# Moving the input term of a selective scan from GpSimd to VectorE, and issuing one load earlier in the feed-forward stage

**Profiler page.** How to read it: one execution, slowest core, us unless ns; L and a number is a source line. 1 busy time by engine, 2 the same in 40 slices (tenths; PEclk the granted TensorE clock), 3 DMA queues, 4 the chain that set the end, 5 groups by cost and what they waited for, 6 DMA issues and landing times. The chain is left out here.

```text
span 8806.1 us, 63509 instructions; the slowest of 8 cores (8700.4 to 8806.1 us)
## 1 busy us (share of the span) xinstructions
PE 3620.7 (41%) x18720; PEld 1898.7 (22%) x18720; DVE 5864.6 (67%) x2857; ACT 3085.1 (35%) x7223; POOL 3541.6 (40%) x1474
## 2 busy tenths in 40 slices
PE   3342432414142331415133241514320078887887
PEld 2231321203031220303122030302210022222222
DVE  1005998989898998989998898989889500000000
ACT  3323444434343343434434343433443122211222
POOL 0103455655565565544455555656555300000000
PEclk9995765657575665657566575756665587777878
DMA  5962322213132322213232221313220322232232
GB/s 119 155 161 60 105 73 70 84 49 96 44 95 64 89 78 55 89 42 104 59 94 73 59 89 41 103 47 96 77 56 13 61 91 91 86 87 78 91 97 93
DMA packets 591519, 707.71 MB, mean 80 GB/s; under 512 B 421471, under 2 KB 421471, under 8 KB 552272
## 3 DMA queue, kind: packets, MB, share of 16 engines
q1 hardware_dynamic: 561136, 608.48, 22.9%
q0 software_dynamic: 30048, 95.17, 6.4%
HBM read 707.33 MB, written 71.84 MB: 88 GB/s over the span
## 5 line engine op out<-in xcount | busy, mean ns | idle before, releaser
L556 POOL TENSOR_TENSOR dbx<-vv,brep 128x4096 bf16<-128x4096 bf16 x256 | 2339.5, 9139 | 1073.2 <-ACT dA L750 678.9
L810 DVE TENSOR_TENSOR_SCAN hc<-dA,dbx 128x2048 bf16<-128x2048 f16 x256 | 1917.9, 7492 | 624.3 <-POOLq L577 582.6
L750 ACT ACTIVATE dA<-delta,a_sb 128x256 f16<-128x256 f32 x4096 | 1662.0, 494 | 1694.2 <-DVE hc L812 1663.8
L812 DVE TENSOR_TENSOR_SCAN hc<-dA,dbx 128x2048 bf16<-128x2048 f16 x256 | 1668.8, 6519 | 0.0
L627 PE MATMUL ps_xz<-xT,w1s_r 128*128 128x256 bf16 x8192 | 1065.1, 294 | 435.9 <-ACT xc L704 275.7
L384 PE MATMUL ps_wo<-wout_r,ybuf 128*128 128x512 bf16 x1024 | 369.5, 504 | 1553.2 <-DVE ybuf L837 1425.2
L565 POOL TENSOR_TENSOR fixb<-dA,scar 128x16 f32<-128x16 f16 x224 | 467.5, 2087 | 1284.4 <-DVE scar L817 1278.1
L627 PEld LDWEIGHTS ps_xz<-xT,w1s_r 128*128 128x128 bf16 x8192 | 839.1, 105 | 634.2 <-issue 466.3
L612 PE MATMUL ps_tr<-ident,x_bf 128*128 128x128 bf16 x256 | 68.1, 266 | 1709.2 <-ACT xT L689 1662.1
L643 PE MATMUL ps_xz<-xT,win_r 128*128 128x256 bf16 x2048 | 413.0, 380 | 700.5 <-ACT zsil L712 521.2
L823 DVE TENSOR_TENSOR hc<-hc,crep 128x4096 bf16<-128x4096 bf16 x256 | 592.5, 2315 | 24.5 <-issue 1.2
(11 more groups left out here) (115 smaller groups left out, 4408.5 us busy)
## 6 DMA issues: line engine op xcount, KB each, us to landing
w1s_r<-win1s_scr SPq DMA_DIRECT2D x256, 1024.0 KB, 5.2
w_r<-w2T_scr SPq DMA_DIRECT2D x512, 256.0 KB, 3.1
win_r<-winT_scr SPq DMA_DIRECT2D x256, 256.0 KB, 2.9
wout_r<-woutT_scr SPq DMA_DIRECT2D x256, 256.0 KB, 2.6
win1s_scr<-p_stage SPq DMA_DIRECT2D x64, 256.0 KB, 3.2
brep<-bc_scr POOLq DMA_DIRECT2D x16, 1024.0 KB, 8.9
crep<-bc_scr POOLq DMA_DIRECT2D x16, 1024.0 KB, 13.2
out<-outsb SPq DMA_DIRECT2D x32, 512.0 KB, 3.9
```

The source lines that it names most:

```text
L556: j = g.tensor_tensor(dbx[jd % 2][:].rearrange("p (n t) -> p n t", n=NST), vv[:, dt * T:(dt + 1) * T].unsqueeze(1) .broadcast_to([P, NST, T]),
L750: jx = s.activation(da_t[:, n * T:(n + 1) * T], delta[dt % 8][:], AF.Exp, scale=a_sb[:, dt * NST + n:dt * NST + n + 1])
L810: jx = v.tensor_tensor_scan(hc[:, 0:HT], dA[jd % 2][:, 0:HT], dbx[jd % 2][:, 0:HT], 0.0, OP.mult, OP.add)
L812: jx = v.tensor_tensor_scan(hc[:, HT:], dA[jd % 2][:, HT:], dbx[jd % 2][:, HT:], 0.0, OP.mult, OP.add)
```

**Timings so far.**

| what | value |
|---|---|
| time, median of 2 runs | 8780.6 us (8779.75 to 8781.44) |
| the profiled execution: time, span of its slowest core | 8809.41 us, 8806.1 us |
| spans of the 8 cores | 8700.4 to 8806.1 us |
| VectorE (DVE) busy in the span | 5864.6 us, 67% |
| GpSimd (POOL) busy | 3541.6 us, 40% |
| ScalarE (ACT) busy | 3085.1 us, 35% |
| TensorE (PE) busy | 3620.7 us, 41% |
| first scan of stage A starts; last store of stage A issued | 759.0 us; 6969.3 us |
| VectorE's gap between the last step of an iteration and the next scan (one seen, 3847 to 3871.5 us) | about 24 us |
| VectorE's idle time that ends in the first instruction of a scan, on GpSimd | 582.6 us in 13 waits, 578.5 us of it the first |

**Task.**

```python
# x: (16, 2048, 1024); state size 16, inner width 2048
xz = einsum('bld,ed->ble', x, W_in); xc, z = split(xz, 2)
xc = silu(causal_conv4(xc))
xp = einsum('bld,ed->ble', xc, W_x)
delta = softplus(xp[..., -1:] * w_dt + b_dt)
B_in, C = xp[..., :16], xp[..., 16:32]
dA = exp(delta[..., None] * A)
dBx = (delta * xc)[..., None] * B_in[:, :, None, :]
# step over the sequence
h = dA_t * h + dBx_t
y_t = einsum('bdn,bn->bd', h, C_t)
...
x = layernorm(x + einsum('ble,de->bld', (y + D_param * xc) * silu(z), W_out))
# feed-forward: W1, W2, each plus scale times a product of rows 1..16 of x
h = gelu(x @ (W1 + scale * m1).T + b1)
x = layernorm(x + h @ (W2 + scale * m2).T + b2)
```

**Change tried.** Three things. GpSimd keeps the product `vv = delta * xc`, now in two buffers, and gives the rest of the making of `dbx` to VectorE, which does it at the head of each step. `dbx` has one buffer in place of two. In stage B the load of `y1cb` is issued before the clearing of `e1z` and `e2z` and their small loads.

```diff
-    vv = tsb("vv", [P, NDT * T], BF16)
+    vv = [tsb(f"vv{j}", [P, NDT * T], BF16) for j in range(2)]
...
-    dbx = [tsb(f"dbx{j}", [P, NST * T], BF16) for j in range(2)]
+    dbx = [tsb(f"dbx{j}", [P, NST * T], BF16) for j in range(1)]
...
-                def emit_dbx(dt):
-                    jd = i * NDT + dt
-                    if jd >= 2:
-                        ev.wait(g, f"scan_{jd - 2}")
-                    ev.wait(g, f"dA_{jd}")
-                    j = g.tensor_tensor(
-                        dbx[jd % 2][:].rearrange("p (n t) -> p n t", n=NST),
-                        vv[:, dt * T:(dt + 1) * T].unsqueeze(1)
-                        .broadcast_to([P, NST, T]),
-                        brep[par][:].rearrange("p (n t) -> p n t", n=NST),
-                        OP.mult)
...
-                vhalf(0)
-                emit_dbx(0)
-                emit_dbx(1)
+                vhalf(0)
                 if i > 0:
                     emit_y1st(g, i - 1)
-                for dt in range(2, 8):
-                    emit_dbx(dt)
                 vhalf(1)
-                for dt in range(8, NDT):
-                    emit_dbx(dt)
...
                     if dt % 8 == 0:
+                        ev.wait(v, f"vH_{i}_{dt // 8}")
                         ev.wait(v, f"zsil_{i}_{dt // 8 * 8 + 7}")
                     jd = i * NDT + dt
-                    ev.wait(v, f"dbxr_{jd}")
+                    ev.wait(v, f"dA_{jd}")
+                    jx = v.tensor_tensor(
+                        dbx[0][:].rearrange("p (n t) -> p n t", n=NST),
+                        vv[par][:, dt * T:(dt + 1) * T].unsqueeze(1)
+                        .broadcast_to([P, NST, T]),
+                        brep[par][:].rearrange("p (n t) -> p n t", n=NST),
+                        OP.mult)
+                    v.drain()
+                    if k > 0:
+                        jx = v.tensor_tensor(
+                            fixb[:],
+                            dA[jd % 2][:].rearrange("p (n t) -> p n t", n=NST)[:, :, 0],
+                            scar[:, dt * NST:(dt + 1) * NST],
+                            OP.mult)
+                        v.drain()
+                        jx = v.tensor_tensor(
+                            dbx[0][:].rearrange("p (n t) -> p n t", n=NST)[:, :, 0],
+                            dbx[0][:].rearrange("p (n t) -> p n t", n=NST)[:, :, 0],
+                            fixb[:], OP.add)
+                    jx = v.memset(dA[jd % 2][:]
+                                  .rearrange("p (n t) -> p n t", n=NST)[:, :, 0:1], 0.0)
+                    v.drain()
...
+                if i2 >= 2:
+                    ev.wait(g, f"y2add_{i2 - 2}_3")
+                j = g.dma_start(out=y1cb[par][:].rearrange("p (tt d) -> p tt d", tt=4),
+                                in_=y1_scr[b, kc * TB:(kc + 1) * TB, :]
+                                .rearrange("(tt p) d -> p tt d", tt=4))
+                ev.inc(j, f"gyl{par}", 16)
+                ev.mark(f"y1ld_{i2}", f"gyl{par}")
+                if kc == 0:
                     if i2 > 0:
                         ev.wait(g, f"wo2_{i2 - 1}_7")
                     g.memset(e1z[:], 0.0)
...
-                if i2 >= 2:
-                    ev.wait(g, f"y2add_{i2 - 2}_3")
-                j = g.dma_start(out=y1cb[par][:].rearrange("p (tt d) -> p tt d", tt=4),
-                                in_=y1_scr[b, kc * TB:(kc + 1) * TB, :]
-                                .rearrange("(tt p) d -> p tt d", tt=4))
-                ev.inc(j, f"gyl{par}", 16)
-                ev.mark(f"y1ld_{i2}", f"gyl{par}")
```

More of the change, by code:

```diff
@@ L544, in vhalf @@
                     for dt in range(h * 8, h * 8 + 8):
-                        j = g.tensor_tensor(vv[:, dt * T:(dt + 1) * T],
+                        j = g.tensor_tensor(vv[par][:, dt * T:(dt + 1) * T],
                                             delta[dt % 8][:],
@@ L805, in _ @@
                     if dt % 8 == 0:
+                        ev.wait(v, f"vH_{i}_{dt // 8}")
                         ev.wait(v, f"zsil_{i}_{dt // 8 * 8 + 7}")
                     jd = i * NDT + dt
-                    ev.wait(v, f"dbxr_{jd}")
+                    ev.wait(v, f"dA_{jd}")
[20 more added lines that the diff above has]
+                    v.drain()
                     HT = NST * T // 2
                     jx = v.tensor_tensor_scan(hc[:, 0:HT], dA[jd % 2][:, 0:HT],
-                                              dbx[jd % 2][:, 0:HT], 0.0, OP.mult, OP.add)
+                                              dbx[0][:, 0:HT], 0.0, OP.mult, OP.add)
                     jx = v.tensor_tensor_scan(hc[:, HT:], dA[jd % 2][:, HT:],
-                                              dbx[jd % 2][:, HT:], 0.0, OP.mult, OP.add)
+                                              dbx[0][:, HT:], 0.0, OP.mult, OP.add)
                     jx = ev.inc(jx, "vc", 1)
@@ L819, in _ @@
                         hc[:].rearrange("p (n t) -> p n t", n=NST)[:, :, T - 1])
-                    jx = ev.inc(jx, "vc", 1)
-                    ev.mark(f"scc_{jd}", "vc")
                     v.drain()
```

**Effect.** Run time went down by 14.2%.

| | before | changed |
|---|---|---|
| time, median | 8783.4 us (10 runs) | 7640.7 us (11 runs, 7495.1 to 7675.0) |
| profiled execution: span of the slowest core | 8806.1 us | 7652.5 us |
| spans of the 8 cores | 8700.4 to 8806.1 us | 7462.0 to 7652.5 us |
| first scan; last store of stage A issued (slowest core) | 759.0; 6969.3 us | 739.1; 5848.2 us |
| VectorE busy | 5864.6 us | 4742.0 us |

The ratio of changed to before is 0.8584, 95% interval 0.855 to 0.8617: 1244 us faster, against 961 us forecast. In several runs of the changed kernel, its profiled one among them, one die ran at a lower TensorE clock than the other; the ratio leaves those out, and corresponds to 0.8584 x 8783.4 = 7540 us.

What follows compares the result with a forecast made beforehand. VectorE, stopped by GpSimd's multiply, was taken to bound stage A. Iterations of 331 us against 388 us save 912 us, stage B 50 us: 8781 - 912 - 50 = 7819 us, predicted as 7820 us, range 7680 to 8020 us.

Steps and rivals of the forecast that it cites:

- the gap between two iterations: Stage A, between iterations: 24 us, added unchanged to 16 x 18.7 + 8 for an iteration of 331 us.
- VectorE bounds stage A and GpSimd's multiply stops it for 7.7 us a step: Stage A: a scan of 4.40 us takes 12.10 us beside GpSimd's multiply; the change removes 7.7 us a step.
- The four operations moved to VectorE: Stage A steps: one multiply of 2.29 us, three operations of 0.18 us, drains of about 0.08 us each; adds 3.15 us.
- ScalarE falls behind in steps 6 to 9: Stage A: TensorE's projections hold ScalarE's dA to 26.6 us a step; 8 us of waiting per iteration.
- Stage B gains 50 us: Stage B: transposes stop waiting for y1cb behind the small loads; some 25 us off at each of two sequences.
- The feared ways to lose time: VectorE's broadcast multiply costs 7.91 us, about 9130 us total, or runs at half rate, 8410 us; slower by over 2%: 0.02.

**Why the prediction was right in its mechanism and short in its size.**

The forecast was a gain of 961 us, and 1244 us came. What was right is why VectorE gets faster; the term that failed is the gap between two iterations, which was carried over unchanged at 24 us and measured 13.3 us.

The main cause of the gain is that GpSimd's multiply for dbx, 7.9 us in each of 256 steps, stopped VectorE for nearly as long as it ran. A scan of 4.4 us took 12.1 us beside it in the kernel before, and the scans take 4.42 us in the changed one. Over all 256 steps the operations that both kernels have on VectorE were busy for 7.1 us a step less. The multiply itself, which GpSimd made in 7.9 us, costs VectorE 2.3 us. That this is a matter of the two engines and not of the buffers and waits between them was shown by putting a multiply of GpSimd that nobody uses beside VectorE in the changed kernel: two halves of at least 4.04 us in each of 160 steps brought the time from 7540 back to 8706.6 us, and VectorE's operations were busy for 7.4 us longer in each of these steps. Four clears of 1.80 us on GpSimd in the same steps, which read nothing, left the scans at 4.42 us and the time at 7593.6 us.

The section "Who interferes with whom" of the Trainium skill's page "SBUF — State Buffer" states this as a rule: an instruction of VectorE with two inputs in SBUF (the on-chip memory that holds the tiles) contends with an instruction of GpSimd that reads SBUF, not with one that only writes it. The traces agree, with 12.10 us for a scan beside the multiply and 4.42 us beside the clear. The same section of the Trainium skill's page says that the lock is exclusive and that issue order decides which of the two blocks. The trace of before agrees: where the scan had started first, at 758.97 us, it was GpSimd's multiply, started at 759.06 us, that took 12.04 us and not 7.9.

Point by point:

- **VectorE bounds stage A and GpSimd's multiply stops it for 7.7 us a step: right.** It was read from one scan that took 12.1 us and one that took 4.4 us. The mean over all steps is 7.1 us; one multiply of each iteration lay in the gap and stopped nothing.
- **The four operations moved to VectorE cost 3.15 us a step, and a step comes to 18.7 us: right.** They took 2.30 + 0.23 + 0.19 + 0.07 us and their drains. A step with nothing beside it took 18.5 us. VectorE's groups of stage A with the gaps between them, waits left out, come to 18.86 us a step, or 18.8 us without the 0.08 us by which the records of the two scans overlap. What lies above 18.5 us is mostly the multiply for vv that stayed on GpSimd: with half of it moved out of the way, VectorE's groups were busy for 39 us less.
- **ScalarE falls behind in steps 6 to 9, at 8 us an iteration: right in kind, a little high.** In the iterations looked at, VectorE's long waits for dA (0.96, 4.49 and 7.36 us) come before steps 8 and 9. They add up to (650.7 - 558.9) / 16 = 5.7 us an iteration on the slowest core. Over the eight cores they go with TensorE's granted clock in stage A: 2.6 and 2.9 us on the two cores with 0.65, 3.2 and 5.0 us on those with 0.64, 4.9 to 5.9 us on the four with 0.62.
- **The gap between iterations stays 24 us: this is the step that failed.** The forecast of an iteration was 16 x 18.7 + 24 + 8 = 331 us, and 319.3 us was measured ((5848.2 - 739.1) / 16). The instructions of the gap and the waits before them come to 21.2 us an iteration before and 13.3 us after. The 24 us were read from one place, and generously, from before the last operations of the last step; and they were taken for something that the change does not touch. But 8 us of the gap came of GpSimd's queue: the store of bcsb and the loads of brep, crep and dtrep stood behind all of an iteration's dbx work, and through delta and dA they delayed the statistics that the normalization waits for. With dbx off the queue that wait fell from 228.0 to 113.6 us in all. Holding the transfers back in the changed kernel brought it back to 237.3 us and the ratio from 0.8584 to 0.8728. Stage A grew by about 5 us an iteration in that run and not by 8, since half of GpSimd's vv multiplies then fell into the gap and no longer beside VectorE's work. Stage A came out 190 us shorter than forecast on the slowest core, and the gap is (24 - 13.3) x 16 = 171 us of that: 45 us because 24 us was more than the mean of 21.2 us, 126 us because the change shortened it. ScalarE's smaller lag gives (8 - 5.7) x 16 = 37 us more, and the slightly longer steps take 0.08 x 256 = 20 us back.
- **Stage B gains 50 us because its transposes no longer wait behind the small loads: right.** With only the load of y1cb issued earlier in the kernel before, 54 us came off (ratio 0.9938, 0.9915 to 0.9962).
- **The feared ways to lose time did not come.** They were that the broadcast multiply costs VectorE the 7.91 us that it cost GpSimd, or twice the multiply with crep. It ran at the rate of the multiply with crep (2298 and 2329 ns).

The sum: stage A from the first scan to the last store took 6210 us before and 5109 us after on the slowest cores of the two profiles, 1101 us less, and 6220.3 - 5072.3 = 1148 us less on core 0. The forecast had 912 us. With stage B's 54 us that makes 1155 to 1202 us of the measured 1244 us (interval 1215 to 1274). The rest, some 40 to 90 us, was not settled. The granted clock is a candidate: over most of stage B it was 0.78 on the slowest core of before and 0.89 on core 0, with 1736 and 1628 us from the first large matmul to the end; in the changed kernel's profile 0.77 to 0.89 as well. In the run with the transfers held back all eight cores had 0.87 to 0.89 there, and that stretch took 1600 to 1625 us, against 1627 to 1736 us on the eight cores before, some 30 us of which are the second sequence's wait for y1cb. A higher clock in stage B would cover the rest; that it does is not shown, since the two kernels were not compared at one clock.

The gain of the shorter gap could not be had alone. With the transfers issued two steps earlier in the kernel before, the wait fell from 228.0 to 114.3 us, but the time went up by 0.4%: GpSimd's first multiply of each iteration, which had run in the gap for nothing, moved beside VectorE's work, where an operation of 0.43 us then took 8.08 us, and the short multiplies for vv moved with it. The two halves of the change need each other: moving dbx both frees the queue and takes away the multiply that the freed queue would put in VectorE's way.

**What to carry to other kernels.**

A long instruction on a busy engine is to be compared with the same instruction elsewhere in the trace: where one form takes 4.4 us here and 12.1 us there, the difference is a stop, and it counts as busy time, not as waiting. A long GpSimd instruction that reads its operands from on-chip memory beside two-input operations of VectorE was added to VectorE's time here, 7.4 us for two halves of 4.04 us, not overlapped; only what fell into VectorE's idle time was free. When work leaves an engine, the transfers that stood behind it in its queue come earlier too: before a gap is carried over unchanged, look at what ends it and in whose queue that starts.

**What the runs showed of the hardware that was not expected.**

- Short operations are stopped as long ones are. An operation on 16 columns, 0.18 us by itself, took 3.87 us beside a half multiply of GpSimd, and in the kernel before the copy of the carry, which has one input only, took up to 7.79 us.
- A clear on GpSimd, which leaves two-input operations alone, did lengthen that one-input copy: up to 1.88 us, in the mean 324 ns, not 198.
- Eight short multiplies of GpSimd in a row (vv, 128x256 each) take 5.05 us alone and 12.87 us beside VectorE, and most of VectorE's operations meanwhile take 0.2 to 0.5 us longer each. The timeline of the changed kernel:

```profile
1322.94 12.87 POOL L545 TENSOR_TENSOR vv<-delta,xc 128x256 bf16<-128x256 f32 x8 [34.08 <-ACT delta L702]
1323.00 4.88 DVE L798 TENSOR_TENSOR_SCAN hc<-dA,dbx 128x2048 bf16<-128x2048 f16 x1
1327.98 0.40 DVE L803 CAST scar<-hc 128x16 f32<-128x16 bf16 x1
...
1328.45 2.67 DVE L807 TENSOR_TENSOR hc<-hc,crep 128x4096 bf16<-128x4096 bf16 x1
```

Here the two engines take turns: each of these operations of VectorE loses less than one short multiply takes alone (5.05 / 8 = 0.63 us), 2.6 us in all. It is not always so. In the kernel before with the transfers issued earlier, eight such multiplies ran through in 5.04 us, and one operation of VectorE, 0.29 us by itself, took 5.50 us. What decides between the two was not tried.
